# Turning the rows two tiles ahead in the expert stages of a macaron block

### What is the reference?

```python
def _L0_ffn_ref(x, gate_up_proj, down_proj, router_w):    # top 2 of 8 experts
    ...
    def step(acc, per_expert):
        gup, dp, cw = per_expert
        gate, up = jnp.split(h @ gup.T, 2, axis=-1)
        y = jax.nn.silu(gate) * up @ dp.T
        return (acc + cw[:, None].astype(acc.dtype) * y, None)
...
x = x + 0.5 * _L0_ffn_ref(_layernorm(x), gate_up_proj, down_proj, router_w)
x = x + _L0_attn_ref(_layernorm(x), W_K, W_Q, W_V, W_O)
x = x + 0.5 * _L0_ffn_ref(_layernorm(x), gate_up_proj, down_proj, router_w)
```

### What does the change do?

In all three engines the rows of tile i + 2 are handled in iteration i, behind the gate-up products (TensorE), the tanh (ScalarE) and the activation (VectorE) of tile i; before, the rows of tile i + 1 were handled at the head of iteration i. Two tiles are turned ahead of the loop instead of one. Buffers, semaphores and SyncE's order of loads stay as they are.

```diff
@@ TensorE
                 turn(f, 0, 0)
+                turn(f, 1, 1)
                 for i in range(MT):
                     u = i % UNROLL
-                    if i + 1 < MT:
-                        turn(f, i + 1, (u + 1) % UNROLL)
                     gate_up(f, i, u, at[i])
+                    if i + 2 < MT:
+                        turn(f, i + 2, (u + 2) % UNROLL)
@@ ScalarE
                 rows_hi(f, 0, 0)
+                rows_hi(f, 1, 1)
                 for i in range(MT):
                     u = i % UNROLL
-                    if i + 1 < MT:
-                        rows_hi(f, i + 1, (u + 1) % UNROLL)
                     if f == 0 and u % 2 == 0 and i >= UNROLL:
                         store(f, i - 4, (u - 4) % UNROLL)
                     tanh(f, i, u)
+                    if i + 2 < MT:
+                        rows_hi(f, i + 2, (u + 2) % UNROLL)
@@ VectorE
                 rows_lo(f, 0, 0)
+                rows_lo(f, 1, 1)
                 for i in range(MT):
                     u = i % UNROLL
-                    if i + 1 < MT:
-                        rows_lo(f, i + 1, (u + 1) % UNROLL)
                     hidden(f, i, u)
+                    if i + 2 < MT:
+                        rows_lo(f, i + 2, (u + 2) % UNROLL)
```

### Where does the old version spend its time?

How to read it: one execution, slowest core, us unless ns; L and a number is a source line. 1 busy time by engine, 2 the same in 40 slices (tenths; PEclk the granted TensorE clock), 3 DMA queues, 4 the chain that set the end, 5 groups by cost and what they waited for, 6 DMA issues and landing times.

```text
span 1670.3 us, 32641 instructions
## 1 busy us (share of the span) xinstructions
PE 1556.0 (93%) x10304; PEld 1423.5 (85%) x10304; DVE 1032.3 (62%) x3547; ACT 776.9 (47%) x2213; POOL 573.1 (34%) x852
## 2 busy tenths in 40 slices
PE   5499999999999999999999999999999999889995
PEld 5489988988898888889888988988898898778984
DVE  6766765665655556555656655565655556667676
ACT  1345554554444444444444444444444455445542
POOL 2766102322333232432333242323334222325432
PEclk9999999999999999999999999999999999989998
DMA  6394532000000000000000000000000011225556
GB/s 246 105 305 138 149 112 97 20 1 1 14 14 20 8 23 4 27 14 14 14 14 20 7 24 10 20 8 20 14 14 20 22 46 31 68 70 156 168 183 226
DMA packets 70879, 102.95 MB, mean 62 GB/s; under 512 B 9149, under 2 KB 58173, under 8 KB 70717
## 3 DMA queue, kind: packets, MB, share of 16 engines
q1 hardware_dynamic: 48252, 56.75, 11.3%
q0 software_dynamic: 12672, 34.69, 6.1%
q10 hardware_dynamic: 9792, 9.44, 1.6%
HBM read 58.56 MB, written 42.28 MB: 60 GB/s over the span
## 4 chain that ended last, share of the span: by engine, by line
PE 74%; DVE 12%; issue 5%; ACT 3%; POOL 2%; DMA 2%; SPq 1%; DVEq 0%; POOLq 0%; ACTq 0%
PE bank L492 16%; PE bank L493 15%; PE bank L494 15%; PE bank L653 6%; PE bank L671 5%; PE bank L660 5%; PE bank L652 3%; PE bank L672 3%; DMA lo_plain<-x_carry 2%; POOL area L1536 2%; PE bank L538 2%; ACT area L884 1%; PE bank L515 1%; PE bank L505 1%; PE bank L568 1%
## 5 line engine op out<-in xcount | busy, mean ns | idle before, releaser
L1536 POOL TENSOR_TENSOR area<-area,rsum 128x128 f32<-128x128 f32 (+1 forms) x512 | 248.7, 506 | 768.4 <-DVE rsum L1325 768.2
L770 ACT ACTIVATE area<-bank 128x512 f32<-128x512 f32 (+1 forms) x528 | 282.9, 538 | 421.2 <-PE bank L494 241.6
L492 PE MATMUL bank<-wall_hi,xhi 128*128 128x256 f32 (+2 forms) x1088 | 357.5, 329 | 4.9 <-DVE xlo L1198 4.3
L884 ACT ACTIVATE area<-area,nmax 128x128 f32<-128x128 f32 (+1 forms) x512 | 228.2, 447 | 276.0 <-DVE nmax L1319 275.9
L1331 DVE COPY area<-bank 128x384 f32<-128x384 f32 x256 | 142.5, 557 | 313.7 <-PE bank L660 311.7
L493 PE MATMUL bank<-wall_lo,xhi 128*128 128x256 f32 (+2 forms) x1088 | 322.6, 297 | 0.0
L494 PE MATMUL bank<-wall_hi,xlo 128*128 128x256 f32 (+2 forms) x1088 | 319.5, 294 | 0.0
L1319 DVE CUSTOM_DVE_ANT_0 area<-bank,causal 128x128 f32<-128x128 f32 (+1 forms) x512 | 162.6, 355 | 109.6 <-PE bank L653 106.6
L492 PEld LDWEIGHTS bank<-wall_hi,xhi 128*128 128x128 f32 (+1 forms) x1088 | 207.3, 191 | 11.7 <-issue 9.8
L492 PE MATMUL bank<-xhi,wall_hi 128*128 128x512 f32 x512 | 213.1, 416 | 2.5 <-DVE xlo L1302 2.5
L493 PEld LDWEIGHTS bank<-wall_lo,xhi 128*128 128x128 f32 (+1 forms) x1088 | 209.7, 193 | 0.1
(11 more groups left out here) (162 smaller groups left out, 2841.2 us busy)
## 6 DMA issues: line engine op xcount, KB each, us to landing
lo_plain<-ffn_w_dram SPq DMA_DIRECT2D x16, 608.0 KB, 7.5
lo_plain<-x_carry SPq DMA_DIRECT2D x72, 129.0 KB
area<-x_slots SPq DMA_DIRECT2D x72, 128.0 KB
y_rows<-area ACTq DMA_DIRECT2D x36, 256.0 KB, 2.9
resid<-x_dram SPq DMA_DIRECT2D x8, 512.0 KB, 7.1
lo_plain<-qk_w_dram SPq DMA_DIRECT2D x8, 512.0 KB, 5.7
hi_plain<-y_tokens SPq DMA_DIRECT2D x8, 512.0 KB, 5.4
lo_plain<-y_tokens SPq DMA_DIRECT2D x8, 512.0 KB, 5.0
```

The lines of the kernel that those rows point to most:

```text
L492: mm(out_, a_hi, b_hi, start=start, stop=False, **kw)
L770: copy = lambda o, i: nc.scalar.activation(o, i, ACT.Copy)
L884: nc.scalar.activation(prob[b][:, cs], prob[b][:, cs], ACT.Exp, bias=nmax[:, b, i:i + 1], scale=-1.0, accum_out=psum_e[:, b, i:i + 1]).the ...
L1536: p.tensor_tensor(prob[b][:, cs], prob[b][:, cs], rsum[:, b, i:i + 1].to_broadcast([P, w]), ALU.mult).then_inc(norm_done, 1)
```

### What were the times without the change?

| | |
|---|---|
| median of 3 runs | 1674.44 us (1673.98 to 1675.26) |
| profiled execution: its own time / span of the trace | 1672.47 us / 1670.3 us |
| first expert stage, transposes of rows from / to | 84.9 / 241.2 us |
| second expert stage, transposes of rows from / to | 1468.9 / 1648.2 us |
| TensorE busy, whole span | 1556.0 us (93%) |

### What was expected?

TensorE was taken to bound both expert stages. Longer waits on second-stage row loads, +10 us, less 1 us for operands ready earlier, and 0 us in the first stage gave +9 us: 1683 us, range 1674 to 1698.

### Faster or slower?

Change in run time: +1.1%.

The changed kernel takes 1694.07 us (median of 4 runs, 1691.59 to 1697.44) against 1674.85 us: 1.1% slower, ratio 1.0113 with a 95% interval of 1.0091 to 1.0135. Its profiled execution took 1697.44 us, with a span of 1695.4 us. That is 25.1 us above the span of the kernel before and so more than the 19.2 us between the medians, as it was the slowest of the four.

The account below looks back on a forecast made before the run.

Parts of the forecast that it names:

- TensorE bounds a steady tile: Both expert stages: TensorE busy 20.00 of 20 us; two transposes a tile move, none is removed, so a steady tile gains nothing.
- the first stage would not move: First expert stage: the transposes themselves release the buffer and move alike, so 0 us.
- the row loads become late: Second stage: transposes want rows at about 1565.8 instead of 1566.77 us, and VectorE's subtraction delays the releasing target by 0.42 us.
- undisturbed tiles would just fit: Second stage: of 1.4 us to spare before a row load is wanted, nothing is left; undisturbed tiles just fit.
- each of 13 waits of TensorE on row loads grows by up to 1.4 us: Second stage: at most 18 us, plus some loads that were just in time; about half taken, +10 us.
- VectorE, freed of its idle time beside the additions: Last 23 tiles: VectorE saves some 0.3 us a tile and loads still land in time, 1668 us; chance of faster 0.12.

### Why the kernel got slower, and where the prediction missed

**The main cause.** The second stage loads its rows into four buffers, and each load is released by the target instruction of the tile four before. The change makes TensorE want the rows about 1.0 us sooner (before the down products of an earlier tile instead of behind them) and lets the target come 0.33 us later, so row loads that used to land in time land late: 30 of the 72 loads came late where 14 had, the idle time of the weight-load queue before the transposes went from 14.9 to 34.1 us, and the kernel from 1674.85 to 1694.07 us. The 1.0 us is measured where no load is late: from the start of a tile's last gate-up matmul to the transposes of the tile four later it is 5.36 us in the kernel before (1561.41 to 1566.77 us) and 4.39 us in the new order with both of the edits that follow (1559.36 to 1563.75 us).

Two edits together take the loss away. With the target computed as soon as its row has landed, so that loads are released early, the new order takes 1674.4 us and the old 1664.93 us: the 19.2 us between the orders became 9.5 us. With token loads and stores moved out of the row loads' queue as well, they take 1659.53 and 1660.34 us, with ratios of 0.9916 and 0.9917 to the kernel before: nothing is left. That does not make the 9.5 us a share of the loss as it was measured. They come from SyncE's queue, which with the early release stands 26.5 us ahead of token loads for VectorE's additions (15.6 us in the old order), and in the changed kernel only 1.3 us. The changed kernel's own trace parts the loss otherwise. Of the 22.2 us by which the second stage grew in the profiled executions, some 10 us (88 matmul records, less the stage's later start) were lost by 1580 us, before its first load of token results. The rest came behind that, mostly among the token loads, where row loads took 5.3 us from issue to landing in the median instead of 2.1 us and the old order had 1.0 us more to bear it. The token loads were not moved without the early release, so what they cost in the changed kernel is not known apart.

**That TensorE bounds a steady tile and the change removes none of its work, so nothing is gained: right.** Freed of late loads, the two orders differ by 0.8 us, with intervals that overlap.

**That the first stage would not move, as the transposes themselves free its buffers: right.** With the new order in the first stage alone the ratio was 1.0002 (0.9985 to 1.002).

**That the row loads become late because they are wanted sooner and released later: right in kind.** The delay of the target was put at 0.42 us and measured 0.33 us (2.20 us from the last gate-up matmul to the end of its target, before 1.87 us).

**That undisturbed tiles would just fit: wrong.** This is the step that failed. The prediction read one load, 2.1 us from the target's end to its last packets, and found the slack to be just zero. Two things were missed. The landing is a little behind the last packet: in the changed kernel before its token loads, issue to landing took 2.0 us at least and 2.1 us in the median, and the issue stands 0.2 us behind the target, so from target to landing it is 2.2 and 2.3 us and not 2.1. With the target 0.33 us later, a target at 1563.61 and a use at 1565.8 leave 2.2 us: the quickest loads just fit, and the median one is 0.1 us late. And loads vary, up to 3.4 us in that part; one was used 3.36 us after its release, with a few packets trickling in behind the bulk. Why it varies stays open. And with a slack of zero every such spread is a wait, because a load can be late and never early enough to give time back. So 16 loads more were late than before, and 42 matmul records, some 5.6 us, were lost in three quiet stretches of 20 us, where the forecast had nothing of its own. The Trainium skill (DMA: Bandwidth & Descriptors, "Anatomy of one DMA") puts a fixed part of about 2.0 us on a DMA issued by GpSimd, most of it completion behind the last byte. The trace shows 2.0 us as the least for whole row loads of 129 KB, which SyncE issues, so it is of the same size; but in the kernel before the packets of such a load ran from 0.9 to 1.8 us behind its issue, so little of it can lie behind the last packet here.

**That each of 13 waits of TensorE on row loads grows by up to 1.4 us, of which about half counts, +10 us: half of what was measured (+19.2 us, forecast +9).** The halving had no row behind it. For what it counted it came near: the matmul queue's 13 waits of 12.0 us became 15 of 25.2 us, +13.2 us. What the sum lacked is the loads that were in time before. They make the weight-load queue wait first, often without a wait that the matmul queue shows, and that queue went from 14 waits of 14.9 us to 30 of 34.1 us, +19.2 us. The sum had no term for the clock either, which by the estimate from the granted clock of the stage (0.95 before, 0.93 after) is some 5 us. It fell again with the early release: 1600 to 1640 us ran at a granted clock of 0.93 and 0.81 in the new order and at 1.00 in the old. A clock of 0.81 is a mix of TensorE's two levels, 2.4 and 1.2 GHz, and came behind idle times of TensorE of 2.3 and 2.4 us. How much of the loss is this clock was not tried alone.

**That VectorE, freed of its idle time beside the additions, might turn the result around: did not happen.** Even with no late loads left the new order was no faster than the old (1659.53 and 1660.34 us).

### What carries over to other kernels?

A prefetch distance has two ends. Moving the use of a buffer one iteration forward helps only if its refill is released one iteration earlier too, so find the instruction that releases the load (here a tiny one that read one column of the buffer) and move that first: doing so without any reordering gained 0.6%, and 0.8% with the queue freed. Then look at the queue again: released early, it ran into a wait for additions ahead of the token loads that had been 1.3 us and became 26.5 us. Where the slack comes out as zero from one reading, expect many of its loads to be waited for, not only those that were late before (here 30 of 72 against 14), and look at what stands ahead of them in their queue.

### What did the runs show of the hardware?

With row loads released early, moving the issue of 1 MB token loads and 0.5 MB stores from SyncE to ScalarE made the row loads land in time (26.9 us of waits became 2.0 us) although the 16 DMA engines were busy for 0.83 of the stretch against 0.76. What changed was which queue the row loads stand in and what is ahead of them there, and not the amount of traffic. The Trainium skill (DMA: Bandwidth & Descriptors, "Issuing engines are not separate DMA queues") says that all issuers share the same DMA engines; the trace fits it: from 1590 to 1640 us the packets of ScalarE's queue took 38.4% and those of SyncE's 22.0% of the time of the same 16 engines.
